# Attention stage of a one-layer language-model tower: values summed four heads at a time, and PSUM bank 7 shared in six turns a tile

**Profile.** How to read it: one execution, slowest core, us unless ns; L and a number is a source line. 1 busy time by engine, 2 the same in 40 slices (tenths; PEclk the granted TensorE clock), 3 DMA queues, 4 the chain that set the end, 5 groups by cost and what they waited for, 6 DMA issues and landing times. The chain is left out here.

```text
span 1217.3 us, 31984 instructions
## 1 busy us (share of the span) xinstructions
PE 1048.1 (86%) x9912; PEld 744.2 (61%) x9913; DVE 776.0 (64%) x2701; ACT 541.8 (45%) x967; POOL 646.0 (53%) x928
## 2 busy tenths in 40 slices
PE   0796974999999999999999971599999999999995
PEld 0242430555555555655555650489999899998995
DVE  6676766667888888888888743345554455544452
ACT  2464550455555555555555551333343334433341
POOL 6424241345555665555555662256666666666653
PEclk9978685899999999999999995799999999999998
DMA  6678784344444444445544310233322232222322
GB/s 222 203 239 287 254 287 103 90 94 110 106 105 107 107 114 110 96 113 109 111 104 103 84 45 22 68 38 53 48 46 49 48 52 44 46 48 51 51 45 27
DMA packets 151373, 122.95 MB, mean 101 GB/s; under 512 B 52490, under 2 KB 144906, under 8 KB 151117
## 3 DMA queue, kind: packets, MB, share of 16 engines
q1 hardware_dynamic: 132060, 95.23, 30.0%
q0 software_dynamic: 19200, 26.33, 11.8%
HBM read 84.05 MB, written 37.59 MB: 100 GB/s over the span
## 5 line engine op out<-in xcount | busy, mean ns | idle before, releaser
L902 DVE CUSTOM_DVE_ANT_0 junk<-psum,masks 128x384 bf16<-128x384 f32 x512 | 276.8, 550 | 67.5 <-PE psum L1112 62.0
L863 ACT ACTIVATE probs<-psum 128x768 f32<-128x768 f32 x256 | 207.4, 811 | 210.0 <-PE psum L1126 207.9
L1390 ACT ACTIVATE gel<-psum,b_col 128x256 f32<-128x256 f32 x312 | 131.0, 471 | 254.7 <-PE psum L1527 254.7
L1366 POOL DMA_INDIRECT out<-y,dst_row x78 | 158.0, 2025 | 158.4 <-DVE y L1477 139.6
L798 POOL TENSOR_SCALAR_AFFINE_SELECT probs<-probs 128x256 f32<-128x256 f32 x256 | 107.8, 421 | 230.5 <-ACT probs L863 229.2
L1138 PE MATMUL psum<-probs,vs 128*17 128x128 f32 x3072 | 214.7, 275 | 1.9 <-POOL probs L800 1.4
L1527 PE MATMUL psum<-xT_e,w 128*128 128x256 f16 x1872 | 212.5, 274 | 2.8 <-ACT xT_e L1381 2.8
L1542 PE MATMUL psum<-w,h 128*128 x1872 | 210.6, 273 | 0.0
L1527 PEld LDWEIGHTS psum<-xT_e,w 128*128 x1872 | 183.9, 98 | 25.3 <-issue 3.2
L1112 PE MATMUL psum<-ks,qz 112*128 112x384 f16 x512 | 149.3, 341 | 54.6 <-DMA ks<-valid_row 18.8
L1542 PEld LDWEIGHTS psum<-w,h 128*128 128x128 f16 x1872 | 181.6, 98 | 20.4
(11 more groups left out here) (152 smaller groups left out, 1210.1 us busy)
## 6 DMA issues: line engine op xcount, KB each, us to landing
w_in<-w SPq DMA_DIRECT2D x32, 512.0 KB, 5.4
vs<-v_rows SPq DMA_DIRECT2D x32, 408.0 KB, 4.7
ks<-k_stack SPq DMA_DIRECT2D x64, 192.0 KB
ks<-k_stack SPq DMA_DIRECT2D x64, 96.0 KB
v_rows<-v_t SPq DMA_DIRECT2D x8, 544.0 KB, 4.1
pe_xs<-pe_tab SPq DMA_DIRECT2D x32, 128.0 KB, 4.4
h_rows<-h_t SPq DMA_DIRECT2D x32, 128.0 KB, 4.0
q_stack<-qk SPq DMA_DIRECT2D x32, 128.0 KB, 2.2
```

Source lines behind the costliest of these rows:

```text
L863: a_.activation(probs[:, p % 4, :, :, :].rearrange("p j a t -> p (j a t)"), flat_pt(p), ACT.Exp, scale=SCALE).then_inc(s_exp, 1)
L902: v_.tensor_tensor_reduce(out=junk[:, s % 2, :], in0=psum[:, s % 2, 0:3 * P], in1=masks[:, r, :], scale=1.0, scalar=-3.0e38, op0=ALU.add, ...
L1366: nc.gpsimd.indirect_dma_start(k.out, bass.IndirectOffsetOnAxis(dst_row[:, u, h:h + 1], 0), y[:, u, h, :], None, compute_op=ALU.add).then_ ...
L1390: nc.scalar.activation(gel[:, u % 2, f, :], psum[:, bank, at:at + SLOT], ACT.Gelu_apprx_tanh, bias=k.b1_col[:, bass.ds(e * FC + f, 1)], sc ...
```

**Starting point.**

| what | value |
|---|---|
| time, median of 3 (lowest, highest) | 1218.95 us (1217.32, 1220.0) |
| the profiled execution: its time, its span | 1219.09 us, 1217.3 us |
| TensorE matmul busy over the span | 1048.1 us (86%) |
| VectorE, ScalarE, GpSimd busy | 776.0 (64%), 541.8 (45%), 646.0 us (53%) |
| TensorE in 300 to 600 us, within the attention stage | 93.2 to 93.7 us of each 100, granted clock 1.00 |
| VectorE there | 81.5 to 82.1 us of each 100 |

**Computes.**

```
qkv = x @ Wqkv + bqkv                       # 16 heads, Dh = 16
# blocks of W = 128 queries; keys of the block before, the own one and the next (3 * 128)
scores = einsum('bhnqd,bhnkd->bhnqk', qb, kwin) * scale
mask = (abs(kpos - qpos) <= W) & (kpos >= 0) & (kpos < S)
attn = softmax(where(mask, scores, -1e30))
h = h + einsum('bhnqk,bhnkd->bhnqd', attn, vwin) @ Wout + bout
gate = softmax(layernorm(h) @ Wg + bg)      # top 2 of 8 experts, then the experts' part
```

**Patch.** Four things. The values are summed four heads (two pairs, a "quad") at a time, so the twenty-four products of a call go by turns to four groups of 32 columns, and there are four calls a tile in place of eight. The transposed row maxima go to bank 7 (columns 128 to 255) in place of bank 0, and the first score of a tile no longer waits for them. Bank 7 is now used in six turns a tile, in a fixed order: ranks, maxima, output transposes, x transposes and gate, attention transposes, projection. The steps of all engines are put at other pairs, and the tail runs through the same loop (`DRAIN` further steps). The score products themselves are as before.

```diff
+QUADS = H // 4
+DRAIN = 4
         def over_tiles(step):
-            for t in range(TILES):
-                step(t // RING, t % RING, t)
+            for t in range(TILES + DRAIN):
+                step(t)
...
         @block.gpsimd
+            def body(t):
                 for p in range(PAIRS):
+                    if known(t):
+                        select(t, p)
+                    if p == 0 and known(t, -3):
+                        x_lo(*tile(t, -3)[1:])
+                    if p == 3 and known(t, -2):
                         inv_std(t - 2)
+                    if p in (5, 6) and known(t, -4):
+                        scatter(*tile(t, -4), (p - 5,))
...
         @block.scalar
+            def exponent(t, p):
+                wait(act, s_pt, t * PAIRS + p + 1)
+                wait(act, s_pv, t * QUADS + p // 2 - 1)
+                a_.activation(probs[:, p % 4, :, :, :]..., flat_pt(p), ACT.Exp, scale=SCALE).then_inc(s_exp, 1)
+            def body(t):
                 for p in range(PAIRS):
+                    if p == 7 and known(t, -1):
+                        att_copy(t - 1)
+                    if known(t):
+                        exponent(t, p)
+                    if p == 2 and known(t, -1):
+                        out_copy(t - 1)
+                    if p == 4 and known(t, -1):
                         att_hi(t - 1)
+                    if p == 4 and known(t, -3):
                         x_copy(t - 3)
+                    if p == 6 and known(t, -3):
                         gate_exp(t - 3)
+                    if p == 7 and known(t, -2):
+                        x_hi(*tile(t, -2))
...
         @block.vector
             def negate_max(t):
                 wait(dve, s_mtr, t + 1)
-                v_.tensor_scalar(mT[:], psum[0:H, 0, 0:P], -1.0, -60000.0, ALU.mult, ALU.max).then_inc(s_mT, 1)
+                v_.tensor_scalar(mT[:], psum[0:H, 7, P:2 * P], -1.0, -60000.0, ALU.mult, ALU.max).then_inc(s_mT, 1)
...
+            def step(t):
+                for p in range(PAIRS):
                     if known(t, 2):
+                        maxima(*tile(t, 2), 2 * p)
+                        maxima(*tile(t, 2), 2 * p + 1)
                     if known(t, -2):
+                        if p == 0:
+                            residual(*tile(t, -2))
+                        if p == 1:
+                            statistics(*tile(t, -2)[1:], 0)
+                        if p == 2:
+                            statistics(*tile(t, -2)[1:], 1)
+                            statistics(*tile(t, -2)[1:], 2)
+                        if p == 6:
+                            norm2(*tile(t, -2)[1:])
+                    if p == 1 and known(t, 1):
+                        wait(dve, s_mrow[t % RING], (t // RING + 1) * 16)
+                        negate_max(t + 1)
+                    if known(t, -4):
+                        if p == 0:
+                            for n in (9, 10, 11):
+                                route(*tile(t, -4), n)
+                        for n in ((), (0, 1), (2, 3), (), (4,), (), (), ())[p]:
+                            place(*tile(t, -4), n)
+                    if known(t, -1):
+                        if p == 3:
+                            normalise(t - 1)
+                        if p == 5:
+                            att_lo(t - 1)
                     if known(t, -3):
+                        if p == 5:
                             gate_max(t - 3)
+                        for n in ((), (), (), (), (), (), (0, 1), (2, 3, 4, 5, 6, 7, 8))[p]:
+                            route(*tile(t, -3), n)
...
         @block.tensor
             def scores(i, u, t, s):
                 if s == 0:
                     wait(pe, s_stack[u], (i + 1) * 9 * 16)
-                    wait(pe, s_mT, t)
...
             def max_transpose(u, t):
                 wait(pe, s_max, t * H + H)
-                nc.tensor.transpose(psum[0:H, 0, 0:P], mx[:, u % 2, :], ident32[:]).then_inc(s_mtr, 1)
+                wait(pe, s_mT, t)
+                wait(pe, s_h2, t - 2)
+                nc.tensor.transpose(psum[0:H, 7, P:2 * P], mx[:, u % 2, :], ident32[:]).then_inc(s_mtr, 1)
...
-            def values(i, u, t, p):
-                wait(pe, s_sel, (t * PAIRS + p + 1) * 2)
+            def values(i, u, t, q):
+                wait(pe, s_sel, (t * PAIRS + 2 * q + 2) * 2)
                 for j in range(3):
-                    for a in range(2):
-                        s = 2 * p + a
-                        last = nc.tensor.matmul(psum[32 * (s % 4):32 * (s % 4) + VW, 6, (s // 4) * P:(s // 4 + 1) * P],
+                    for n in range(4):
+                        p, a = 2 * q + n // 2, n % 2
+                        last = nc.tensor.matmul(psum[32 * n:32 * n + VW, 6, q * P:(q + 1) * P],
                                                 vs[:, u % 2, j, a * PAIRS + p, :], probs[:, p % 4, j, a, :],
                                                 start=(j == 0), stop=(j == 2), skip_group_check=True)
                 last.then_inc(s_pv, 1)
...
+            def step(t):
                 for p in range(PAIRS):
+                    if known(t):
+                        scores_t(*tile(t), p)
+                    if known(t, 2):
+                        scores(*tile(t, 2), 2 * p)
+                        scores(*tile(t, 2), 2 * p + 1)
+                    if p == 1:
+                        if known(t, -1):
+                            values(*tile(t, -1), QUADS - 1)
+                        if known(t, -4):
+                            rank(t - 4)
                         if known(t, 1):
+                            max_transpose((t + 1) % RING, t + 1)
+                    if p in (3, 5, 7) and known(t):
+                        values(*tile(t), p // 2 - 1)
+                    if p == 3 and known(t, -1):
+                        out_transpose(t - 1)
+                    if p == 4 and known(t, -3):
+                        x_transpose(*tile(t, -3)[1:])
+                    if p == 5 and known(t, -3):
                         gate(t - 3)
+                    if p == 6 and known(t, -1):
+                        att_transpose(t - 1)
                     if p == 7 and known(t, -1):
+                        project(t - 1)
```

More of the change, by code:

```diff
@@ L669, in over_tiles, with known, tile @@
         def over_tiles(step):
-            for t in range(TILES):
-                step(t // RING, t % RING, t)
-        def known(t, n):
-            return not isinstance(t, int) or 0 <= t + n < TILES
+            for t in range(TILES + DRAIN):
+                step(t)
+        def known(t, n=0):
+            return 0 <= t + n < TILES
+        def tile(t, n=0):
+            return (t + n) // RING, (t + n) % RING, t + n
         def flat_pt(p):
@@ L686, in load @@
                 t = i * RING + u
-                wait(sp, s_pv, (t - RING) * PAIRS + PAIRS)
+                wait(sp, s_pv, (t - RING) * QUADS + QUADS)
                 at = t * P + (t // NB) * 2 * P
@@ L711, in load_values @@
                 at = t * P + (t // NB) * 2 * P
-                wait(sp, s_pv, (t - 1) * PAIRS)
+                wait(sp, s_pv, (t - 1) * QUADS)
                 sp.dma_start(vs[:, r, :, :, :].rearrange("p j h w -> p j (h w)"),
@@ L736, in store_x @@
                 sp.dma_start(k.x_rows[bass.ds(t * P, P), :], x2[:, u, :]).then_inc(s_xo[u], 16)
-            def body(i, u, t):
+            def body(t):
                 if known(t, 1):
-                    max_row(*ahead(i, u, 1))
+                    max_row(*tile(t, 1)[:2])
                 if known(t, 3):
-                    load(*ahead(i, u, 3))
-                    load_mask(*ahead(i, u, 3))
+                    load(*tile(t, 3)[:2])
+                    load_mask(*tile(t, 3)[:2])
                 if known(t, 1):
-                    load_values(*ahead(i, u, 1))
+                    load_values(*tile(t, 1)[:2])
+                if known(t, -3):
+                    store_x(*tile(t, -3)[:2])
                 if known(t, -2):
[L747 to L750, removed]
+                    store(*tile(t, -2)[:2])
+                if known(t):
+                    load_residual(*tile(t)[:2])
             for t in range(3):
@@ L756, in _ @@
                 load_mask(0, t) if t < 2 else None
+            sp.wait_ge(s_zero, RING)
+            sp.wait_ge(s_zq, RING)
             load_values(0, 0)
@@ L759, in _ @@
             load_mask(0, 2)
-            sp.wait_ge(s_zero, RING)
-            sp.wait_ge(s_zq, RING)
             over_tiles(body)
[L763 to L766, removed]
             sp.wait_ge(s_h2o, TILES * 16)
@@ L773, in _ @@
             g_ = nc.gpsimd
-            for u in range(RING):
-                g_.memset(ks[:, u, :, :].rearrange("p q t -> p (q t)").bitcast(F32), 0.0).then_inc(s_zero, 1)
             def inv_std(t):
@@ L791, in scatter, with select @@
                       .then_inc(s_sc1[u], 16)
-            def body(i, u, t):
-                for p in range(PAIRS):
[L796 to L802, removed]
```

(123 more changed lines are left out.)

**Effect.** Run time went down by 3.1%.

The changed kernel takes 1181.04 us (median of four, 1179.8 to 1183.21) against 1219.09 us before: ratio 0.9691, 95% interval 0.9671 to 0.9712, so 38 us or 3.1% less. Its profiled execution took 1179.8 us with a span of 1178.0 us.

The account below looks back on a forecast made before the run. TensorE was taken to bound the attention tile: 16.1 - 0.5 - 2.2 = 13.4 us, meeting VectorE's 13.31, plus 0.9 us of waits, 14.3 us. Over some 29 tiles, 1.8 x 29 = 52 us less: 1167 us, between 1137 and 1197.

Parts of the forecast that it names:

- TensorE sets the pace before the change: Attention stage: TensorE, busy 15.20 of 16.10 us a tile, sets the pace; VectorE, 13.31 us, is coupled through two score banks.
- The values would save 2.2 us a tile: Value products on TensorE: eight calls, 6.2 us a tile, become four calls of 1.0 us, 4.0 us a tile.
- The transpose of the maxima into bank 7 would save 0.5 us a tile: TensorE's path: the first score's wait after the transposed maxima is dropped, put at 0.5 us a tile.
- the term for waits: Attention tile: 0.9 us added to TensorE's 13.4 us for less well hidden VectorE work, giving 14.3 us.
- the negation: Attention tile, part of the 0.9 us for waits: the negation waits behind a long call of values; no separate size.
- the bank's turns: Attention tile, part of the 0.9 us for waits: bank 7 changes hands six times; no separate size.
- the routing steps in a row: Attention tile, part of the 0.9 us for waits: seven dependent routing steps stand in a row; no separate size.
- Some 29 full tiles: Attention stage: the saving of 1.8 us a tile counts over some 29 full tiles, 52 us in all.
- The experts' stage stays: The experts' stage was claimed to stay as it is, with no time saved there.
- The strongest way to the slower side: Attention tile: only change-overs saved, bank 7's turns cost 1.5 us; 16.5 us a tile, 1231 us; slower by over 0.2%: 0.09.

**Why the prediction was right in direction and range, and too hopeful by 14 us.**

The forecast was 1167 us, between 1137 and 1197 us, 52 us less than before; measured were 1181 us, 38 us less.

The main cause of the 38 us is that TensorE sums a tile's values in half the time, because twenty-four products overlap on four groups of columns where twelve overlapped on two. Twenty-four products by turns on four groups of 32 columns start (0.85 - 0.275) / 23 = 0.025 us apart and hold TensorE 0.78 us; twelve on two groups started 0.052 us apart and held it 0.77 us. A tile's values went from 6.2 to 3.1 us. With this part alone the kernel took 1196.5 us, 23 us less than before. With the whole change but for the order of the products (first two groups, then the other two) a tile's values took 4.0 us and the kernel 1200.2 us, so half of the gain went. Of the 3.0 us that the values gave up, the turns over all four groups are 0.9 us; the other 2.1 us are there even with the groups two and two, from four calls in place of eight: within a call the second two groups start while the first still run, and there are half as many changes to other work.

Point by point:

- TensorE sets the pace before the change, with VectorE close behind through the two score banks. Right in part; VectorE was nearer than the prediction took it: shortening each of the sixteen maxima a tile from 0.55 to 0.29 us in the kernel before took 34.5 us off it, although TensorE was busy 94% of the time there. A tile then took 15.1 us, so 1.0 of the 16.1 us had been waits for VectorE, which the prediction counted as TensorE's own path.
- The values would save 2.2 us a tile, by an estimate of 0.035 us a product. The mechanism was right and the size too small: 0.025 us a product and 3.0 us a tile. The Trainium skill, page "TensorE: Matmul & The Clock Gate", section "Measured speedup vs the span model", has a speedup of 2.38 times for three column tiles with 512 streamed columns. This case agrees in kind, with 128 streamed columns: 2.1 times as many products started (0.052 / 0.025) from two groups to four. A single group was not run here.
- The transpose of the maxima into bank 7 would save 0.5 us a tile. The idle time did go. Alone it was worth 4 us in all (1215.5 us), because the projection then waited 0.39 us for VectorE to clear the shared bank.
- The step that failed is the term for waits: the prediction took the busier engine's time and added 0.9 us for waits between the engines, 14.3 us a tile. TensorE's bound by the same sum, with the measured values, would be 12.6 us, and VectorE's 13.31 us; the tile came to 15.1 us, so waits and stretched work are 1.8 us, twice the term. VectorE's busy time grew to 13.6 us a tile on average (90.0% of 15.1), and it stands idle the other 1.5 us: 0.4 us a tile for the output transposes, and for masks 6.9 us (up to 1.2 us at a time) and for scores 5.0 us in 300 us of the attention stage, among others. TensorE waits 0.91 us for the gate's exponential before the attention transposes, because both go through bank 7. Of the causes that the prediction named, that turn of the bank shows; the negation does not (VectorE waited 0.3 us for the transposed maxima, once from 220 to 665 us). What the bank's turns and the routing steps in a row cost in time no run parts. Of the 3.0 us won on TensorE's values and the 0.5 us of its idle time, 1.0 us reached the tile.
- Some 29 full tiles. Right: at 1.0 us each they make 29 us of the 31 us that the steady part gave (501.3 to 470.0 us from first to last maximum).
- The experts' stage stays. Right, to 0.3 us. Not foreseen: the tail between the last maximum and the experts fell by 6.8 us. With the values alone the tail stays at 79.2 us, against 80.2 us before and 73.4 us after, and in the changed kernel with two groups of columns it is 74.4 us, so this belongs to the new schedule with its tail run through the same loop.
- The strongest way to the slower side was that four groups overlap no better than two. Products on four groups start twice as close together.

What stops the changed kernel at 15.1 us was settled in two steps. Narrow maxima (over 128 keys in place of 384) bought it only 13 us (1168.1 us), since masks then came up to 4.3 us late: before it loads the residual rows the load queue waits until an older store has landed. Moving that load behind the next stacks alone changed nothing (1180.2 us), and together with the narrow maxima it gave 1144.0 us, 36 us less. In the other direction, 0.9 us a tile more of value products on TensorE cost 19 us. So VectorE in its loop with TensorE is the limit, and the queue the next one, close behind it. The wait of 0.91 us for the gate's exponential still stood in the kernel of 1144.0 us, so it did not by itself hold the tile at 15.1 us; what it costs was not tried.

**What to carry to other kernels.**

Small products that fill only 32 columns should go to all four column groups by turns, instruction by instruction; grouping them two and two costs time even when the instructions are the same (19 us here). A busy share of 94% does not prove that an engine sets the pace alone: here the relief of another engine took 34.5 us off. When the busiest engine is relieved, expect only the distance to the next limit, here a third of what the values gave up, and look for that limit in the queues too: here waits of about 1 us for loads in a few tiles were the sign that the queue was almost level with the pace. Removing a wait that is seen (9 us for masks) can buy nothing as long as another engine fills the gap; test it together with relief of that engine.

**What the runs showed of the hardware.**

- Products on one pair of column groups overlap with those on the other pair even when the pairs come one after the other: two groups and then the two others, in one call of twenty-four, took 1.08 us from first start to last end (0.035 us from start to start), where a call of twelve on two groups took 0.84 us (0.052 us). By turns over all four the twenty-four took 0.85 us (0.025 us).
- Some of VectorE's small instructions are longer beside GpSimd's. In the changed kernel the routing weights' instruction (line 985, 2 elements a row) took 0.70 us beside a GpSimd subtraction and 0.32 us in a tile where that had ended:

```profile
498.65 0.67 POOL L785 TENSOR_TENSOR x<-xs,x 128x256 f16<-128x256 f32 x1
498.65 0.70 DVE L985 TENSOR_SCALAR entry<-g,gs 128x2 f32<-128x2 f32 x1
...
513.76 0.67 POOL L785 TENSOR_TENSOR x<-xs,x 128x256 f16<-128x256 f32 x1
...
514.85 0.32 DVE L985 TENSOR_SCALAR entry<-g,gs 128x2 f32<-128x2 f32 x1
```

  The Trainium skill, page "SBUF — State Buffer", section "Who interferes with whom", says that VectorE and GpSimd share one pair of ports as an exclusive lock. These rows agree with that, since the stretched instruction ends with GpSimd's (499.35 and 499.32 us); no run here isolates it, and the shorter one had another GpSimd instruction beside it (a select, 514.74 to 515.15 us). It may be why a wait for a mask is paid only in part: the second tile waited 1.25 us for its mask and took 15.80 us in place of 15.10 (transposes of the maxima at 484.87, 499.97 and 515.77 us), while this instruction and the next but one (line 992, 0.37 and 0.15 us) were 0.6 us shorter together.
- A store of 128 KB takes 4.8 us from issue to landing (median of 32, changed kernel), and a queue that waits for it issues nothing else meanwhile (nothing from 499.95 to 505.54 us in the changed kernel with narrow maxima).
